# First group's rows chosen by 0/1 matmuls on chip, the other groups' by smaller DRAM pieces; seven of the second group's maxima ahead of the first scores

**Profile.** One profiled execution on the slowest core, in us unless ns is written; L12 is line 12 of the kernel. 1 busy time (PEld: TensorE's weight loads), 2 busy tenths in 40 slices (PEclk: granted clock), 3 DMA queues, 4 the chain that ended last, 5 costly groups with the idle time before them and its releaser, 6 DMA issues.

```text
span 347.8 us, 5459 instructions; the slowest of 8 cores (333.2 to 347.8 us)
## 1 busy us (share of the span) xinstructions
PE 257.7 (74%) x2232; PEld 160.2 (46%) x2232; DVE 192.7 (55%) x379; ACT 129.9 (37%) x220; POOL 55.5 (16%) x87
## 2 busy tenths in 40 slices
PE   7637319397028216996999699898599999899990
PEld 6334118386013002342343144233468788688890
DVE  1799594574019616476468367994724686120016
ACT  4213331565000254644455264676446431111131
POOL 7100000110000000111012011230006344123211
PEclk9965956788557555587688678889869999999998
DMA  5833000035648722477257300000000000000001
GB/s 153 76 76 79 4 0 2 1 116 117 169 115 220 154 88 89 150 220 243 88 167 219 103 0 2 2 2 0 1 4 3 2 2 0 4 2 0 0 2 60
DMA packets 12850, 23.76 MB, mean 68 GB/s; under 512 B 2904, under 2 KB 8984, under 8 KB 12436
## 3 DMA queue, kind: packets, MB, share of 16 engines
q1 hardware_dynamic: 7476, 11.27, 12.4%
q10 hardware_dynamic: 4672, 11.78, 11.6%
q0 software_dynamic: 672, 0.27, 1.1%
HBM read 20.24 MB, written 3.13 MB: 67 GB/s over the span
## 4 chain that ended last, share of the span: by engine, by line
PE 56%; DMA 16%; DVE 12%; SPq 6%; issue 5%; ACT 3%; ACTq 0%; DVEq 0%
PE psum L1484 17%; DMA q_rows<-q_scratch 8%; PE psum L1129 8%; PE psum L1112 7%; PE psum L1079 5%; PE psum L1537 5%; DMA q_rows<-minus_max_rows 5%; SPq L620 3%; SPq L631 2%; PE psum L537 2%; PE psum L1573 2%; DMA d_fa_reward_by_group<-in_conv_rows 2%; PE psum L548 1%; PE psum L736 1%; PE psum L1125 1%
## 5 line engine op out<-in xcount | busy, mean ns | idle before, releaser
L1005 DVE TENSOR_REDUCE max_partial<-psum 128x1 f32<-128x512 f32 (+2 forms) x112 | 65.8, 627 | 62.6 <-PE psum L1079 52.0
L1079 PE MATMUL psum<-k_rows,q_rows 100*128 100x512 bf16 (+2 forms) x160 | 50.0, 379 | 32.6 <-DMA q_rows<-q_scratch 31.2
L965 ACT ACTIVATE probabilities<-psum 128x1024 f32<-128x1024 f32 (+3 forms) x72 | 51.3, 739 | 50.8 <-PE psum L1112 50.4
L1079 PEld LDWEIGHTS psum<-k_rows,q_rows 100*128 100x128 bf16 x160 | 16.5, 113 | 68.7 <-issue 29.7
L1112 PE MATMUL psum<-q_rows,k_rows 103*128 103x512 bf16 (+3 forms) x144 | 39.2, 371 | 10.4 <-DMA q_rows<-minus_max_rows 9.0
L1129 PE MATMUL psum<-probabilities,v_rows 128*32 128x512 f32 (+3 forms) x288 | 34.5, 557 | 0.2 <-ACT probabilities L965 0.2
L904 POOL TENSOR_SCALAR_AFFINE_SELECT probabilities<-probabilities 128x256 f32<-128x256 f32 x32 | 14.5, 454 | 83.4 <-ACT probabilities L965 83.4
L117 POOL TENSOR_TENSOR gated_low<-gated_raw,gated_high 128x512 fp32r<-128x512 f32 x14 | 18.0, 1288 | 52.7 <-ACT gated_high L1321 27.4
L1484 PE MATMUL psum<-gelu_low,h_T_rounded 128*128 128x512 f32 x64 | 25.0, 391 | 1.7 <-ACT gelu_raw L1332 1.7
L1484 PE MATMUL psum<-gated_low,h_T_rounded 128*128 128x512 f32 x64 | 25.1, 393 | 0.1
L1484 PE MATMUL psum<-gelu_high,h_T_rounded 128*128 128x512 f32 x64 | 25.0, 390 | 0.0
(11 more groups left out here) (210 smaller groups left out, 458.2 us busy)
## 6 DMA issues: line engine op xcount, KB each, us to landing
h_T_raw<-in_h_T ACTq DMA_DIRECT2D x16, 512.0 KB, 10.7
w_T_raw<-in_w_T ACTq DMA_DIRECT2D x6, 512.0 KB, 15.1
k_rows<-k_scratch SPq DMA_DIRECT2D x4, 444.0 KB
k_scratch<-parts SPq DMA_DIRECT2D x4, 384.0 KB, 5.0
k_rows<-k_scratch SPq DMA_DIRECT2D x4, 296.0 KB
x<-in_x SPq DMA_DIRECT2D x1, 1024.0 KB, 6.9
q_scratch<-parts SPq DMA_DIRECT2D x2, 384.0 KB, 7.5
q_rows<-q_scratch SPq DMA_DIRECT2D x4, 192.0 KB
```

The lines of the kernel that those rows point to most:

```text
L965: act.activation(PR[:, gs % RPS, pr, :, off:512], m.ps[:, b0:b0 + 2, off:512], ACT.Exp).then_inc(e_dn, 1)
L1005: v.tensor_reduce(mxp[:, h, tiles, c], bank.rearrange("p (a b) -> p a b", a=number), AX_X, ALU.max).then_inc(red, 1)
L1079: mm = nc.tensor.matmul(m.ps[:, bank, col:col + kn], Q[0:MASKED, HG * n + h, P * i:P * i + P], K[0:MASKED, HG * n + h, k0:k0 + kn], start= ...
```

**Starting point.**

| what | value |
|---|---|
| time, 3 runs | 349.11 us median (348.25 to 350.25) |
| the profiled execution's own time | 349.25 us |
| its span, slowest core (0); all cores | 347.8 us; 333.2 to 347.8 us |
| granted TensorE clock, core 0; dies | 0.787; 0.810 and 0.811 |
| PE / DVE / ACT / POOL busy | 257.7 / 192.7 / 129.9 / 55.5 us |
| DVE `L1005`, maxima of a unit | x112, 627 ns each |
| PE `L1079`, matmuls of the units | x160, 379 ns each |
| ACT `L965`, exponentials | x72, 739 ns each |
| ACT `L936`, `L939`, a look at a weight piece (two passes) | x4 each, 1056 ns each |
| chain that ended last | PE 56%, DMA 16%, DVE 12%, SPq 6%, issue 5%, ACT 3% |

**Computes.**

```python
x = _layernorm(x + _L0_attn_ref(x, ...))          # long convolution, then layer norm
x = _layernorm(x + _L0_xattn_ref(x, ctx_1024, Wq, Wkv, Wout, bout))
x = _layernorm(x + _L0_ffn_ref(x, ...))           # gated feed-forward, 256 -> 1024 -> 1024 -> 1024 -> 256

# _L0_xattn_ref: 16 heads of 16, 1024 queries, 154 + 1024 keys
q = x @ Wq
kv = jnp.concatenate((mem, x), axis=1) @ Wkv
k, v = jnp.split(kv, 2, axis=-1)
dots = jnp.einsum('bhid,bhjd->bhij', q, k) * scale
mask = j_idx > i_idx + mem_len
dots = jnp.where(mask[None, None], -jnp.inf, dots)
out = jnp.einsum('bhij,bhjd->bhid', softmax(dots), v)
return out @ Wout + bout
```

**Change tried.** Q and K of the first group no longer go through DRAM. Matmuls with a 0/1 matrix (`select`) pick a head's 96 rows out of the three parts into PSUM, and ACT copies them to `Q` and `K`. K is now two tiles, `k_rows_early` (context padded to 160 columns, and 512 own keys) and `k_rows_late` (512 own keys), each with its own scratch in DRAM, so that groups 1 to 3 are loaded in pieces. Projections, splits and copies are reordered around this: parts 0 to 3 begin before the second half of x is ready; 6 and 7, and most values, follow the first group's maxima. GpSimd takes over the splitting of weights and six of the third parts. The four constant rows come from memsets and four DMAs, and the values of the last 26 context keys from six 256-wide matmuls instead of 32 small ones. The causal mask leaves TensorE: DVE adds it while it takes the maximum (`tensor_tensor_reduce`). Seven units of the second group stand in front of the first scores, not 14; the other seven are spread over the first group's stage. The max rows are loaded by SyncE's queue. The weight loads begin in the first group's stage, and ACT looks at its four pieces in the second's. The context keys come sixth and seventh of ten score steps.

```diff
@@ -32,6 +32,9 @@
 KEYS = L + M
...
 KT = 10
+CK = KP - L
+KE = CK + L // 2
...
 class Mem:
...
@@ -272,29 +274,53 @@
...
+        for rows in m.K:
+            gp.memset(rows[TR:MR, :, :], 1.0).then_inc(m.ones, 1)
...
+        heads = m.ident_bf[:, :].rearrange("p (d h) -> p h d", d=DH)[:, 0:HG]
+        for part, (t, run) in enumerate(TERM_RUNS):
+            to = m.select[:, 0, part, :, DH * t:DH * (t + run)].rearrange("p h (r d) -> p h r d", r=run)
+            gp.tensor_copy(to, heads.unsqueeze(2).to_broadcast([P, HG, run, DH])).then_inc(m.sel_rd, 1)
+        for t, run in TERM_RUNS:
+            for part in range(run):
+                gp.tensor_copy(m.select[:, 1, part, :, DH * (t + part):DH * (t + part + 1)], heads).then_inc(m.sel_rd, 1)
...
+        for n, (high, low, raw) in enumerate((m.w, m.c)):
+            gp.wait_ge(w_hi, n + 1)
+            split_low(gp, high[:, :, :], low[:, :, :], raw[:, :, :]).then_inc(m.wsp, 2)
...
+        for rows, name, cols, first, to, n in ((m.K[0], "key_mask_rows", KP, L, 0, CK), (m.K[0], "key_mask_rows", KP, 0, CK, KE - CK),
+                                               (m.K[1], "key_mask_rows", KP, KE - CK, 0, KP - KE), (m.Q, "tile_rows", OWN, 0, 0, OWN)):
+            src = bass.AP(a[name].tensor, first, [[cols, NO], [0, H], [1, n]])
+            gp.dma_start(rows[TR:MASKED, :, to:to + n], src).then_inc(m.fixed_ld, 16)
...
@@ -352,9 +380,13 @@
...
@@ -469,19 +501,12 @@
...
-        def weight_lows():
-            for n, (high, low, raw) in enumerate((m.w, m.c)):
-                v.wait_ge(w_hi, n + 1)
-                split_low(v, high[:, :, :], low[:, :, :], raw[:, :, :]).then_inc(m.wsp, 2)
-        def wout_low():
-            v.wait_ge(w_hi, 3)
-            split_low(v, m.wo[0][:, :, :], m.wo[1][:, :, :], m.wo[2][:, :, :]).then_inc(m.wosp, 2)
+        rest = m.remainder
...
@@ -587,119 +611,159 @@
...
-    plan = [("c", 0, 0, M), ("c", 1, 0, M)]
-    plan += [(kind, mt, c0, 512) for mt in range(2) for kind, c0 in (("k", 0), ("q", 0), ("k", 512))]
+    plan = [("c", 0, 0, CK), ("c", 1, 0, CK), ("k", 0, 0, 512), ("k", 1, 0, 512)]
+    plan += [(kind, mt, c0, 512) for mt in range(2) for kind, c0 in (("q", 0), ("k", 512))]
...
+    sel_plan = [(h, n, first, cols) for h in range(HG) for n, first, cols in ((0, 0, CK), (2, 0, 512))]
+    sel_plan += [(h, n, 0, 512) for h in range(HG) for n in (4, 5)]
...
+        def load_keys(g, half, written, count):
+            sp.wait_ge(wr[written], 16 * count)
+            rows, dram = m.K[half], m.k_dram[half]
...
-        for n in range(FIRST_HEADS):
+                source = (g // 2 * 3 + part) * P * cols + HG * (g % 2) * cols
+                src = bass.AP(dram.tensor, source, [[0, run], [H // 2 * cols, DH], [1, HG * cols]])
+                sp.dma_start(rows[DH * t:DH * (t + run), HG * g:HG * g + HG, :], src).then_inc(m.qk_ld[g - 1], 16)
...
+        def load_queries(g, written):
...
+        for n in (0, 2, 1, 3):
             write(n)
-        load(0)
-        for n in range(FIRST_HEADS, UNITS):
+        load_keys(1, 0, 0, 2)
+        for n in (4, 5):
             write(n)
-        for g in range(1, NG):
-            load(g)
+        load_queries(1, 2)
+        load_keys(1, 1, 3, 1)
+        for g in (2, 3):
+            load_keys(g, 0, 1, 2)
+        m.load_max_rows(sp, 0)
+        for n in (6, 7):
+            write(n)
+        for g in (2, 3):
+            load_queries(g, 4)
+            load_keys(g, 1, 5, 1)

     def gpsimd(gp):
...
+        for n in range(4):
+            third_part(gp, n, p3)
+        gp.wait_ge(m.w_hi, 3)
+        split_low(gp, m.wo[0][:, :, :], m.wo[1][:, :, :], m.wo[2][:, :, :]).then_inc(m.wosp, 2)
+        for n in range(6, 8):
+            third_part(gp, n, p3)
...
+    def selected(act, i):
+        h, n, first, cols = sel_plan[i]
+        rows = m.Q if n == 4 else m.K[1] if n == 5 else m.K[0]
+        to = CK if n == 2 else 0
+        act.wait_ge(sel_mm, i + 1)
+        act.activation(rows[0:TR, h, to:to + cols], m.ps[0:TR, SEL_BANK[i % 2], 0:cols], ACT.Copy).then_inc(sel_cp, 1)
...
     def scalar(act):
...
+        first_part(act, 4)
+        first_part(act, 5)
+        selected(act, 0)
+        selected(act, 1)
+        second_part(act, 4)
+        selected(act, 2)
+        second_part(act, 5)
+        for i in range(3, m.selections):
+            selected(act, i)
+        for n in range(4, 10):
+            v_copy(act, n)
+        first_part(act, 6)
+        first_part(act, 7)
+        second_part(act, 6)
+        second_part(act, 7)
...
-            third_part(last - 1)
+        remainder(v, 4)
+        remainder(v, 5)
+        third_part(v, 4, p3v)
+        third_part(v, 5, p3v)
...
@@ -730,40 +794,80 @@
...
-            for h in range(HG):
-                for i, (kt, wt, xt) in enumerate((kt, wt, xt) for kt in range(2) for wt in (wl, wh) for xt in (cl, ch)):
-                    columns = wt[:, kt, 2 * D:3 * D].bitcast(F32).rearrange("p (g h d) -> p h g d", g=NG, h=HG)
-                    mm = nc.tensor.matmul(m.ps[32 * h:32 * h + TAIL, bank, 0:NG * DH], xt[:, kt, P:M].bitcast(F32),
-                                          columns[:, h], start=(i == 0), stop=(i == 7), tile_position=(0, 32 * h))
+            for i, (kt, wt, xt) in enumerate((kt, wt, xt) for kt in range(2)
+                                             for wt, xt in ((wh, cl), (wl, ch), (wh, ch))):
+                mm = nc.tensor.matmul(m.ps[:, bank, 0:D], xt[:, kt, P:], wt[:, kt, 2 * D:3 * D], start=(i == 0), stop=(i == 5))
...
-    def tensor(pe):
+    def first_half(pe):
         pe.wait_ge(m.tr_l, 2)
-        qk_tile(pe, 2)
+        for n in range(2, 4):
+            qk_tile(pe, n)
+        for n in range(2, 4):
+            v_tile(pe, n)
+    def select(pe, i):
+        h, n, first, cols = sel_plan[i]
+        pe.wait_ge(*((p3v, n - 3) if n in (4, 5) else (p3, n + 1)))
+        if i >= 2:
+            pe.wait_ge(sel_cp, i - 1)
+        for part in range(3):
+            mm = nc.tensor.matmul(m.ps[0:TR, SEL_BANK[i % 2], 0:cols], m.select[:, 1 if n == 4 else 0, part, h, :],
+                                  parts[:, n, part, 0:cols], start=(part == 0), stop=(part == 2))
+        mm.then_inc(sel_mm, 1)
...
+    def second_half(pe):
         pe.wait_ge(m.tr_l, 4)
-        for n in range(3, 5):
+        for n in range(4, 6):
             qk_tile(pe, n)
-        for n in range(2, 6):
+        pe.wait_ge(m.sel_rd, len(TERM_RUNS) + len(TERMS))
+        pe.wait_ge(v_cp, 4)
+        for i in range(2 * HG):
+            select(pe, i)
+    def queries_and_late_keys(pe, h):
+        for i in range(2 * HG + 2 * h, 2 * HG + 2 * h + 2):
+            select(pe, i)
+    def late_values(pe):
+        pe.wait_ge(sel_cp, len(sel_plan))
+        for n in range(4, 10):
             v_tile(pe, n)
-        for n in range(5, 8):
+    def late_queries_and_keys(pe):
...
@@ -771,13 +875,13 @@
...
-        units += [(h, [(0, 0, 0, 256, True), (256, 0, L, M, False)], slice(0, 1), 0, 1, 256 + M),
-                  (h, [(0, 1, 0, 512, True)], slice(1, 2), 0, 1, 512),
...
+        units += [(h, [(0, 0, CK, 256), (256, 0, 0, M)], slice(0, 1), 0, 1, 256 + M, 256),
+                  (h, [(0, 1, CK, 512)], slice(1, 2), 0, 1, 512, 0),
...
@@ -844,42 +952,61 @@
...
+    FRONT = 7
...
+        count = NU if n else NU + LATER - FRONT
...
+    LOOK_DURING = {(1, si): [ACT_PIECES[si - 4]] for si in range(4, 8)}
...
+    def load_max_rows(sp, n):
+        sp.wait_ge(mt_rd, n + 1)
+        sp.dma_start(Q[MASKED:MR, HG * n:HG * n + HG, :].rearrange("o h (i l) -> o (h i) l", l=P),
+                     MT[:, :]).then_inc(mr[n], 16)
...
     def scalar(act):
...
-        for i in range(LOAD_BEFORE):
-            load(i)
...
-        for i in ACT_PIECES:
-            look(i)
...
+                if (n, si) == FREE:
+                    for ready, count in m.writes:
+                        act.wait_ge(ready, count)
+                    ffn_scales()
                 for i in LOAD_DURING.get((n, si), ()):
                     load(i)
+                for i in LOOK_DURING.get((n, si), ()):
+                    look(i)
...
@@ -999,9 +1116,16 @@
...
+            if mask is not None:
+                k = masked_units.index(n * NU + u)
+                if k >= 2:
+                    v.wait_ge(red, masked_units[k - 2] + 1)
+                v.tensor_tensor_reduce(masked[k % 2][:, 0:width], bank, m.mask[:, mask:mask + width], 1.0, LOWEST, ALU.add, ALU.max,
+                                       mxp[:, h, tiles, c]).then_inc(red, 1)
+                return
...
@@ -1025,14 +1149,15 @@
...
         maximum(0)
-        for u in range(LATER):
+        m.remainder(v, 6)
+        max_rows(0)
+        m.remainder(v, 7)
+        for u in range(FRONT):
             unit(1, u)
-            if u == 1:
-                max_rows(0)
...
@@ -1071,16 +1196,13 @@
...
-                                      K[0:MASKED, HG * n + h, k0:k0 + kn], start=True, stop=not masked)
-                if masked:
```

(102 more changed lines are left out.)

308 lines of the change are left out of this document (136 added, 172 removed).

**After the run.** The edit saved 7.9% of the run time.

The changed kernel takes 321.98 us (median of 10, 320.14 to 330.24) against 349.23 us (median of 10, 347.19 to 352.10): a ratio of 0.921, with a 95% interval of 0.9169 to 0.9251, or about 27 us less. The profiled execution took 323.85 us (349.25 before).

What follows compares the result with a forecast made beforehand. It took the first group's DRAM round trip to delay the first score and TensorE to be nearly always busy in attention (27.2 of 30 us). Sum: 349.1 - 24 - 2 = 323 us; 312 to 337 holds it 8 times in 10.

Steps and rivals of the forecast that it cites:

- main term: Between first projections and first score: first score at about 114 us instead of 137.6, 24 us saved.
- attention: Attention stages, TensorE nearly always busy: masks leave it, seven units and ACT's weight passes come back; net 2 us saved.
- Main cause: Before the first score: the first group makes no DRAM round trip, and the second group's rows should be there in time.
- The way to the first score: After the first projections: selections, units from about 82 to 101 us, late values and projections, max rows; first score about 114.
- The selections: First group before the first score: 16, of three matmuls and a copy each; about 18 us of TensorE, 10 among the units.
- The late values and projections: After the first units, before the first score: late values and two projections take 6 to 10 us by the clock.
- The max rows: Last step before the first score: they take 4 to 6 us, which hide seven units.
- The masks: Three stages with units: 16 mask matmuls per group at 0.29 us leave TensorE, about 10 us; DVE reads stay near 0.69.
- The seven units: First attention stage: seven units of maxima come back into it and cost 4.5 us.
- ACT's looks at the weights: Attention stages: ACT's eight weight passes of 1.06 us come back, of which 4 us are charged.
- The rival: Masked maximum costs twice a plain one, DVE passes TensorE in every stage; near 351 us; any slower result given 0.05.

**Why the total was right, and which steps behind it were wrong.**

The prediction named 323 us, and the kernel takes 321.98. Its main term, 24 us before the first score, held. Of the two smaller parts, attention was put at 2 us less and measured 5.3 less, nearly all of it by a difference in clock; the feed-forward part was left out and took 5.1 us more.

**Main cause, right.** The first scores come 25.0 us earlier, at 112.35 us instead of 137.4 (the prediction said about 114). With the first group's rows sent through DRAM again, and all else as changed, the first score came at 126.75 us and the time was 335.88 us: 14.4 of the 25.0 us are the missing round trip. In the kernel before, TensorE started the first unit at 101.9 us (median of the cores) after waiting for these rows; in the changed kernel it does at 81.95. The other 10.6 us answer in size to a second wait of the kernel before, 13.5 us on core 0, until 128.8, for the second group's rows, which is in no chain after. What removed it, the smaller pieces, the earlier first projections or the weight loads moved behind the first scores, was not taken apart. The traces show only the sum: the core moved 7.80 MB between 77 and 129 us before, 2.21 MB of it by ACT's queue, which carries the weights, and 3.75 MB between 77 and 112 us after.

**The way to the first score, partly wrong.** The units were put at 82 to 101 us with TensorE and DVE about level; they ran from 82.5 to 97.9 and DVE was hardly ever idle. Its 28 reads took 15.4 us, less than 28 times the 0.63 us of a record, since records overlap. The selections were put at 18 us of TensorE, from 0.42 us a matmul; they kept it busy for 10.2 us. A record of 512 columns lasts 0.38 us, but the next one starts well before its end. The late values and projections took 9 us, inside the 6 to 10. The max rows were put at 4 to 6 us and needed 4.8 to 8.9 (median 7.6) on SyncE's queue, which also carries the key pieces; issued by GpSimd's queue they landed in 5.0.

**The masks, wrong.** The prediction took 16 masking matmuls of 0.29 us per group off TensorE and booked 10 us for it in attention. Putting them back on TensorE left the first score at 112.5 us and attention at 105.85 us, where they were. The step that failed was to take the length of a record for its price. In that run a masking matmul has a record of 0.22 us, and the next matmul starts 0.06 us after it; on a slow core of the kernel before it was 0.31 and 0.11 us. So the 48 masks of three groups were worth 3 to 5 us (an estimate from these starts) and not 10. When they came back, TensorE's busy time in attention rose from 89.4 us to 90.6 only, at a clock of 0.935 instead of 0.92. By size they can't be told from nothing here, and whether TensorE sets the pace of attention stays open. On DVE the masks cost nothing either, as foreseen: a masked maximum of 512 columns took its place for 0.61 us, a plain one for 0.60.

**The seven units, wrong.** They were charged 4.5 us in the first stage. With 14 units in front, none of the seven left in that stage, attention took 105.65 us instead of 106.0. The next group's max rows were issued 6.5 us earlier, but TensorE's waits for such rows between the groups rose from 2.1 to 5.1 us, so that its next first score came only 1.4 us earlier. The stage ends with a transfer, and in these two runs a unit more or less in it cost nothing.

**Attention, a difference in clock.** The 5.3 us are medians over cores that did not run alike. In the kernel before, four cores had a granted clock of 0.76 to 0.78 in attention and took 113.2 to 115.2 us, and four had 0.87 to 0.95 and took 106.6 (median); the changed kernel had 0.89 to 0.96 on all and took 106.0. One core of each at 0.95 and 0.96 took 103.2 and 103.1 us. One thing did change inside: TensorE's waits for the max rows between the groups fell from 7.7 us, on the four faster cores of before, to 2.1. Before, GpSimd issued these transfers; now SyncE does, which has little else to do. With the transfers back on GpSimd's queue these waits were 5.45 us and attention took 111.75. But that run isn't simply the kernel before: with the context's keys in seventh and eighth place of ten (six and seven counted from zero), GpSimd's last triangle of a group, behind which it issues, comes later. And the shorter waits bought nothing here, since TensorE's idle time in attention stayed where it was, 16.2 us on those four cores before and 16.9 after. Some of it now lies elsewhere; the 4 us that were charged for ACT's looks at the weights were not tested, and on the chain of the slowest core three of the four stand between exponentials (at 159, 162 and 166 us).

**The feed-forward part, missed.** No term stood for it, since the change doesn't touch it; it takes 99.25 us and not 94.15. After two matmuls of its second layer TensorE stops for about 2.5 us on all 8 cores, on none before. The releaser that the profile names, the last split of the gate, isn't what these matmuls need: the parts that they read had been written long before, the one that the next matmul reads by 234.5 us on core 1. With 128 waits that do nothing in front of TensorE's program the hole is gone and the part takes 95.0 us; with the 64 masking matmuls back it takes 94.65. So about 4 of the 5.1 us come from where the instructions lie. The clock fell with the hole, to 0.81 of full speed between 241 and 250 us on core 1, where it had been 1.00; the kernel before had 1.00 in its second layer. With the first group through DRAM the hole is absent too, yet the part took 97.25 us; on core 0 of that run the clock was still 0.50 between 240 and 246 us, early in the part.

**The rival.** The strongest way to no gain was a masked maximum at twice the price of a plain one, with 351 us. It cost the same.

**What was luck.** The sum set -2 for attention, where like clocks show about nothing, and nothing for the feed-forward part, where +5.1 was measured. At like clocks the three parts add up to about 20 us less and not 26 (an estimate: 25.0 and 0.6 less, 5.1 more). The total came out right because the kernel before, from which the gain is counted, ran attention at the low clock on its slowest cores: these four spanned 343.6 to 347.8 us and the others 333.2 to 340.7. On another chip, beside the run with 14 units in front, whose first score, attention and rest are those of the changed kernel within 0.4 us, the kernel before took 344.65 us: 23.5 us more and not 27. Whether the change itself helps the clock is open. The range of 312 to 337 us held the result, but a right total says little of such terms.

**What to carry to other kernels.**

When a stage's wait is for data that make a round trip through DRAM, ask first whether on-chip matmuls can permute them. Here 48 matmuls and 16 copies removed 14 us, while TensorE and ACT would have stood idle. Read the price of a short instruction from one start to the next and not from the length of its record: 0.06 us and 0.22 us for a masking matmul. Before a difference between two profiles is explained, compare the granted clock core by core in the same part; here it made up a difference of 5 us. Look for the wait that ends last at each stage's front, here a transfer of 12 KB, and ask what lies before it in its queue. Then move it only with what it displaces in mind: put ahead of six larger pieces, with two writes and twelve more pieces behind them, it brought the first score 5 us forward and cost about 15 us in the end.

**What the runs showed of the hardware.**

TensorE can stop, with its data long there, at a place that depends on how many instructions come before. In the changed kernel the hole lies two matmuls behind the branch that chooses between the two forms of a layer, and the trace has a packet of the instruction queue in it: two packets of 0.03 MB together between 240 and 246 us, the first at about 242 us, while TensorE idled from 242.1 to 244.56. The Trainium skill, "Runtime: NRT & Kernel Launch", section "Instruction fetch mechanics", says that instructions are fetched in blocks of 256, and that a taken branch whose target lies outside the blocks at hand waits for one to be fetched. By that, 128 more instructions would shift the branch against the blocks, and the traces agree: no hole with 128 waits more, nor with 64 masking matmuls more. That the stop is a fetch remains argued: two matmuls still run behind the branch, and with the 128 waits three packets of that queue move between 228 and 248 us on core 0 while TensorE doesn't stop.

A transfer of 12 KB takes 4.8 to 8.9 us on a queue that still carries key pieces and 5.0 to 5.3 us on another. In the kernel before it took 6.2 to 7.0 us before the first scores, on GpSimd's queue, so a queue of its own doesn't make it fast. The Trainium skill, "DMA: Bandwidth & Descriptors", section "Issuing engines are not separate DMA queues", says that transfers interleave on the same 16 DMA engines whichever engine issues them, and that issuing from several saves only the time of issuing. Here the median landing still fell from 7.6 to 5.0 us with the issuer changed, more than that sentence leaves room for, and the measurement decides. How much of that is the queue and how much the moment of issue, this run doesn't separate.

A matmul's record is longer than the time for which it holds TensorE. At a granted clock of 1.00 one of 128 columns has a record of 0.22 us and the next starts after 0.06 us. DVE's records overlap too, a read-out of 0.09 us with the whole of it: a fused maximum with a mask of 512 columns took its place for 0.61 us, a plain maximum for 0.60.

The cores of one execution can run at different clocks through a whole part: 0.76 to 0.78 on four cores of the kernel before and 0.87 to 0.95 on the other four, with 113.2 to 115.2 us against 103.2 to 109.4 for the same instructions. From 172 to 192 us it was 0.81 on core 0 and 1.00 on core 3.
